# Where the list weights of a graph network are gathered: 392 of 728 gathers moved into the first layer

**Profiler page.** One profiled execution on the slowest core, in us unless ns is written; L12 is line 12 of the kernel. 1 busy time (PEld: TensorE's weight loads), 2 busy tenths in 40 slices (PEclk: granted clock), 3 DMA queues, 4 the chain that ended last, 5 costly groups with the idle time before them and its releaser, 6 DMA issues.

```text
span 9994.2 us, 186417 instructions
## 1 busy us (share of the span) xinstructions
PE 6040.4 (60%) x57703; PEld 3664.1 (37%) x57703; DVE 8380.1 (84%) x16367; ACT 3431.5 (34%) x3765; POOL 6617.9 (66%) x5174
## 2 busy tenths in 40 slices
PE   1000551055566568888677777777777777777777
PEld 0000331033333334555444444444444444444444
DVE  7499992077777767878899999989999999999998
ACT  0000442066666640000233333333333334333333
POOL 2731777744444427777488788668888867888884
PEclk8555665588888889989899999999999999999999
DMA  4200222099999978888455555435555544555554
GB/s 138 59 22 1 20 20 57 20 309 309 314 315 316 311 235 182 217 197 195 145 132 136 134 134 134 132 110 136 135 134 135 133 112 126 136 132 136 132 135 116
DMA packets 756532, 1496.35 MB, mean 150 GB/s; under 512 B 305229, under 2 KB 318984, under 8 KB 754588
## 3 DMA queue, kind: packets, MB, share of 16 engines
q1 hardware_dynamic: 492441, 1030.82, 31.1%
q0 software_dynamic: 169648, 174.14, 17.1%
q10 hardware_dynamic: 93268, 277.07, 7.0%
HBM read 1159.71 MB, written 321.78 MB: 148 GB/s over the span
## 4 chain that ended last, share of the span: by engine, by line
DVE 34%; PE 21%; issue 18%; DMA 13%; POOL 10%; ACT 2%; DVEq 1%; SPq 0%; ACTq 0%; POOLq 0%
PE psum L1701 15%; DVE scr L1348 11%; DMA ring<-codes 9%; DVE scr L1339 9%; POOL weight_list L645 8%; DVE state L1267 5%; PE psum L1712 4%; DMA ring<-dense 3%; DVE ring L1292 2%; ACT ring L865 1%; DVE node L1148 1%; POOL rows L650 1%; POOL ring L637 1%; DMA ring<-in_dst,agg_t 1%; DVE node L1183 1%
## 5 line engine op out<-in xcount | busy, mean ns | idle before, releaser
L1701 PE MATMUL psum<-ring,parts 128*64 128x448 fp8e4 x41160 | 4688.8, 370 | 2639.4 <-DVE scr L1348 1264.1
L650 POOL DMA_INDIRECT rows<-table,idx_list x3640 | 4863.0, 1336 | 2027.7 <-issue 1070.7
L1701 PEld LDWEIGHTS psum<-ring,parts 128*64 128x64 bf16 x41160 | 2624.1, 113 | 4688.8 <-issue 3983.8
L880 ACT COPY scr<-psum 128x896 f32<-128x896 f32 x2058 | 1863.5, 906 | 2932.7 <-PE psum L1712 2838.0
L1348 DVE TENSOR_TENSOR scr<-psum,scr 128x896 f32<-128x896 f32 x2058 | 2216.7, 1077 | 158.8 <-ACT scr L880 145.0
L1339 DVE TENSOR_TENSOR scr<-scr 128x896 f32<-128x896 f32 x2016 | 2168.1, 1075 | 0.0
L1324 DVE TENSOR_TENSOR scr<-psum,scr 128x896 f32<-128x896 f32 x1344 | 1453.5, 1081 | 514.2 <-DMA ring<-codes 374.3
L865 ACT CAST ring<-ring 128x1792 fp8e4<-128x1792 bf16 x686 | 1122.1, 1683 | 927.6 <-DVE ring L1292 925.9
L1267 DVE SCALAR_TENSOR_TENSOR state<-state,same_st,rows 128x64 f32<-128x64 f32 x3640 | 1005.0, 276 | 439.4 <-DMA rows<-table,idx_list 405.9
L1712 PE MATMUL psum<-w_ring,w_pick 128*64 128x448 bf16 x8232 | 1197.2, 358 | 0.0
L645 POOL DMA_INDIRECT weight_list<-ell_w_d,scr x728 | 771.4, 1060 | 461.9 <-issue 244.5
(11 more groups left out here) (204 smaller groups left out, 2826.5 us busy)
## 6 DMA issues: line engine op xcount, KB each, us to landing
ring<-dense SPq DMA_DIRECT2D x1372, 448.0 KB
ring<-codes SPq DMA_DIRECT2D x686, 448.0 KB
dense<-ring ACTq DMA_DIRECT2D x343, 448.0 KB, 6.8
list_sums<-state ACTq DMA_DIRECT2D x280, 416.0 KB
rows<-table,idx_list POOLq DMA_INDIRECT x3640
w_ring<-codes SPq DMA_DIRECT2D x882, 24.5 KB
table<-node SPq DMA_DIRECT2D x60, 256.0 KB, 3.0
weight_list<-ell_w_d,scr POOLq DMA_INDIRECT x728
```

The costliest lines, as they stand in the source:

```text
L650: pool.indirect_dma_start(out=rows[:, s, i, :], out_offset=None, in_=table, in_offset=bass.IndirectOffsetOnAxis(ap=at, axis=0)).then_inc(g ...
L880: sc.copy(to.rearrange("p (h n) -> p h n", h=2), psum[:, at:at + 2, 0:HALF_BLOCK]).then_inc(w_copied, 1)
L1701: last = pe.matmul(bank[at + half][h * D:(h + 1) * D, 0:HALF_BLOCK], part[:, tile], of, start=n == 0, stop=n == 2)
```

**Starting point.**

| | us |
|---|---|
| median of three runs | 9966.69 |
| the profiled execution's own time | 9996.05 |
| its span in the profile | 9994.2 |
| busy: VectorE | 8380.1 (84%) |
| busy: GpSimd | 6617.9 (66%) |
| busy: TensorE matmul | 6040.4 (60%) |
| busy: ScalarE | 3431.5 (34%) |

**Reference program.**

```python
def _sage_pool_layer(x, src, dst, W_pool, b_pool, W_self, W_neigh, bias):     # layers 0 and 1
    m = relu(x[src] @ W_pool + b_pool)
    agg = segment_max(m, dst, num_segments=N_NODES)
    return x @ W_self + agg @ W_neigh + bias
...
for i in range(N_LAYERS):                                                      # layers 2, 3, 4
    msg = x[src] * edge_atten
    agg = segment_sum(msg, dst, num_segments=n)
    h = (agg + x) @ W1[i] + b1[i]
    ...
```

**Modification.**

`gather_weights` takes a range. 336 gathers stay where they were; the other 392 go into layer 0, 56 of them behind the 104 row gathers of each list and ahead of the sums of the list before.

```diff
+WEIGHTS_EARLY = LIST_STEPS - 4 * LIST_TILES * LIST_GROUPS
...
-            def gather_weights():
+            def gather_weights(begin, end):
 
                 pool.wait_ge(ell_w_kept, 16)
-                for j in range(LIST_STEPS):
+                for j in range(begin, end):
                     pool.indirect_dma_start(
...
             def gather_lists(k):
 
+                late = (LIST_STEPS - WEIGHTS_EARLY) // LIST_GROUPS
...
                                 gather_row(k, n % SLOTS, i, idx_list[:, j:j + 1])
+
+                        if k == 0:
+                            gather_weights(WEIGHTS_EARLY + late * b, WEIGHTS_EARLY + late * (b + 1))
                     if b >= 1:
...
             pool.wait_ge(list_ready, 1)
-            gather_weights()
+            gather_weights(0, WEIGHTS_EARLY)
...
                     if k == 0:
                         pool.wait_ge(edges_in, 16 * 10)
                         pool.iota(base_i, pattern=[[0, 1]], base=0, channel_multiplier=STEPS).then_inc(same_ready, 1)
+                        gather_weights(WEIGHTS_EARLY, LIST_STEPS)
                     gather_rows(k, GEN_TURNS)
```

**Outcome.** The kernel now needs 3.4% less time.

The kernel takes 9637.08 us (median of four runs, 9631.26 to 9639.88) against 9976.14 us for the kernel before in the same comparison (9955.73 to 10004.05): a ratio of 0.9658, 95% interval 0.9632 to 0.9683. The profiled execution has a span of 9636.7 us, 357.5 us less than before.

A forecast was written before the change was run, and what follows sets the result against it. GpSimd's weight gathers were taken to hold up layer 0's start, and DMA engines to bound that layer. A 370 us stall less 10 us gains 360; less 50 and 30, net 280 us, to 9687 us, range 9620 to 9770.

The forecast's parts named there:

- the stall between the code table and the first layer: Start of layer 0: engines wait for first gathered rows, 1607 to 1980 us, about 370 us; the whole stall goes.
- GpSimd ready before the table: Code table build: with 336 early gathers left, GpSimd is through near 1450 us, before the table; rows start about 1548.
- The lead of the code loads: Before layer 0: code loads could run ahead by a ring of seven during the wait; losing that costs 10 us.
- The bursts: List ends in layer 0: 56 gathers together make next rows 17 us late; charged 8 us for six lists, 50 us.
- The code ring hides part of a late fold: List ends in layer 0: code loads running ahead hide part of the 17 us lateness, leaving 8 us charged a list.
- Small transfers on full DMA engines: Layer 0, DMA engines 98% busy: the late weight gathers' small transfers cost 30 us.
- The rival in which the kernel gets slower: Layer 0: transfers queue behind code loads, over 2 us a gather, 60 us and more stall a list; 10,000 us; slower 0.03.

**Why the prediction was right, and which terms were off.**

The forecast was 9687 us, a net gain of 280 us; measured was 9637 us, a gain of 339 us between the medians. The direction and the mechanism held, and the time lies inside the range, but the charges were too large. Layer 0 works in seven blocks, and one list of gathered rows is folded in each; times below are from the start of the execution, and "blocks two to seven" run from the first block's close to the seventh's.

- **Main cause: the stall between the code table and the first layer.** Before, layer 0 had its codes and its first tile, and VectorE then waited 372.7 us for the first 13 gathered rows, because GpSimd was still gathering weights that no engine reads before layer 2. After the change the first row is folded at 1598.46 us in place of 1980.21 us, without a wait. The prediction put the stall at about 370 us. With half the move (196 gathers, 28 to a list) the early gathers ended at 1716 us, 129.1 us of the wait came back, and the kernel took 9741.21 us, where half the gain would have been about 9806 us: the gain goes with the time at which GpSimd is free, against the table's end, not with the number of gathers moved.
- **GpSimd ready before the table: right.** It was forecast to be through near 1450 us; it was through at 1432.7 us and then sat idle for 108.19 us, until the table was done. So about 80 more gathers of 1.25 us fit ahead of the table (an estimate from that idle time; it wasn't tried). They would not have been free: each takes about 0.13 us from VectorE's compares, as the last section shows, so the table would have ended some 10 us later (an estimate from that rate).
- **The lead of the code loads, charged 10 us: not seen.** In the stall the code loads could run ahead, and giving that up was charged. The first block closed 387.1 us sooner, more than the first fold's 381.8 us. 7.6 us of this come from a table that is done sooner, which the prediction didn't have.
- **The bursts, charged 50 us: right in kind, too large.** They cost 34 us. With the same 56 gathers spread as 7 behind each 13 row gathers, blocks two to seven took 1435.5 us in place of 1469.4 us, as before the change (1435.7 us). The prediction's sum for one list's end was 16 us (the last 13 rows), 70 (56 weights), 18 (14 sums), 16 (the next list's first 13 rows) and 12 for their landing: 132 us, against a lead of 115 us that VectorE's fold has from the release of the last slot. In the list with the longest wait the release was at 2947.68 us and the first fold of the next list at 3073.58 us: 125.9 us, 7.7 us of them waited, so the lead was 118 us there; over the six list ends it was 118 to 125 us. GpSimd's own terms were right to 2 us. No run shows a landing of 12 us: where VectorE waited, it folded 1.8 to 4.4 us behind the 13th gather. The waits were 1.7 to 7.7 us a list at five of the six list ends, not 17 us.
- **The code ring hides part of a late fold: not so.** The forecast let the loads that run ahead into a ring of seven hide part of the lateness. The waits for rows were 17.6 us, and the waits for codes came to another 15 us more than with the gathers spread. VectorE also expands the codes and so frees the ring, and the loads fall off while it waits: around the wait of 7.7 us the DMA engines' share was 0.51 over 10 us, against 1.02 (fully busy) at the same place with the gathers spread. This stage is bound by its DMA engines, so that time is not made up. The loss is not in proportion to the wait: with 70 gathers to a list VectorE waited 102.1 us for rows, and the waits for codes were only 21 us longer than with the 56 spread; why is open.
- **Small transfers on full DMA engines, charged 30 us: the mis-sized term.** With the late gathers left out altogether the six blocks took 1424.8 us, with them spread 1435.5 us: at most 11 us, no more than lies between the two kernels without late gathers in layer 0. The rival in which the kernel gets slower (tiny transfers queue behind the code loads, over 2 us a gather, 60 us of stall a list) did not come about: the 56 gathers took 71.3 us, 1.27 us each, with the DMA engines 98% busy.

Together: 387.1 us before the first block closes, less 33.7 us in the rest of layer 0, plus 5 us in the later layers, is 358 us between the two profiled executions. That is 19 us more than between the medians, because the profiled execution of the kernel before, at 9996.05 us, lies 20 us above its median.

**What to carry to other kernels.**

When one engine issues a chore that is needed late and then the work that starts a stage, the chore's end is the stage's start: look for the stretch in which the other engines show 0.00 us and the issuing one doesn't, and move just enough of the chore for GpSimd to be free when the other condition is met. Move it in small pieces between the paced pieces of the next stage: the average room in a stage (755 of 1590 us busy) says little, since a burst is free only while it fits the consumer's lead, here 118 to 125 us of rows; 28 gathers did, 56 in a row missed by up to 8 us, 70 by up to 22 us, and 56 in eight pieces cost nothing.

**What the runs showed of the hardware that was not expected.**

VectorE's compares of the table are slower beside GpSimd's gathers. The two timelines in the same stretch, first the kernel before, where GpSimd still gathers, then the kernel after, where it is idle (98 compares each, bf16 to bf16):

```profile
1480.87 11.23 DVE L1217 TENSOR_SCALAR ring<-ring 128x128 bf16<-128x128 bf16 x98
1492.02 11.29 DVE L1217 TENSOR_SCALAR node<-ring 128x128 bf16<-128x128 bf16 x98
```

```profile
1479.98 10.09 DVE L1224 TENSOR_SCALAR ring<-ring 128x128 bf16<-128x128 bf16 x98
1489.99 10.09 DVE L1224 TENSOR_SCALAR node<-ring 128x128 bf16<-128x128 bf16 x98
```

The instructions are the same and take 11% to 12% longer, about 0.13 us for each gather (1.15 us in 11.2 us, in which GpSimd issues nine at 1.25 us each). The cost goes with the gathers issued, not with GpSimd's busy time: in the kernel before one of the gathers shows 22.01 us, and the compares inside it keep the fast pace:

```profile
1441.08 22.01 POOL L645 DMA_INDIRECT weight_list<-ell_w_d,scr  x1 [4.66 <-issue]
```

```profile
1442.23 10.09 DVE L1217 TENSOR_SCALAR ring<-ring 128x128 bf16<-128x128 bf16 x98
1452.24 10.12 DVE L1217 TENSOR_SCALAR node<-ring 128x128 bf16<-128x128 bf16 x98
```

The seven stretches of 98 compares behind that gather make up the 7.6 us by which the table was done sooner; with 238 early gathers in place of 336 it was done at 1529.83 us, 10 us sooner again. The Trainium skill, page SBUF — State Buffer, section Who interferes with whom, says that `tensor_scalar` in a 2-port mode and GpSimd contend for a shared pair of ports, and that the loser "fully blocks". This case's traces agree that VectorE is slower beside GpSimd's gathers, but not that it is blocked for a whole gather: a gather shows 0.94 us of busy time, and the compares lost 0.13 us to it. That the ports are the cause, and whether these compares run in a 2-port mode, no run shows.

The same shows in layer 0, in the instructions that expand the codes: busy time and mean ns in blocks two to seven, before (no weight gathers there) and then with the 56 gathers spread.

```profile
L1292 DVE TENSOR_SCALAR ring<-ring,lane 128x1792 bf16<-128x1792 bf16 x580 | 384.2, 703 | 0.0
```

```profile
L1300 DVE TENSOR_SCALAR ring<-ring,lane 128x1792 bf16<-128x1792 bf16 x580 | 396.1, 723 | 0.0
```

The blocks took 1435.7 and 1435.5 us all the same: VectorE's waits for codes were shorter by about as much (317.0 and 303.2 us in these blocks), as the code loads set the pace there (DMA engines 97% busy).

The gathers keep their pace under load: 1.25 us each with DMA engines 2% busy, and 1.27 us at 98%. The Trainium skill, page DMA: Bandwidth & Descriptors, section Why small descriptors are slow (HBM only), says that each DMA operation carries a fixed 32 bytes of descriptor metadata over the fabric. For the 392 late gathers, 128 elements of 4 bytes each, no run here shows a cost that stands out from the 11 us between like kernels.
